# A recommendation tower on one core: the third tile's interaction behind the last z products, the instruction sequences in another order

## The chip, the cores and the metric

The kernel runs on one core of a Trainium2 chip. The metric is the device time of one execution in microseconds. TensorE (PE) does the matmuls, VectorE (DVE) and ScalarE (ACT) the elementwise work, GpSimd (POOL) issues the gathers, SyncE (SP) issues most of the other transfers. Each engine works through its own list of instructions in the order in which the program gives them, and engines meet at semaphores.

## The reference

For 512 samples, 26 rows of 64 numbers are looked up in 26 tables; a dense input of 256 numbers goes with them. An interaction block and three layers follow (cut to what matters; NI is 33):

```python
e = jnp.stack([tbl_0[ids[:, 0]], ..., tbl_25[ids[:, 25]]], axis=1)
x = layer_norm(dense_t @ Wd.T, gd, bd)
y = layer_norm(jnp.einsum('bnd,ed->bne', sparse_t, Ws), gs, bs)
y = jnp.einsum('bne,pn->bep', y, Wsi)
y = layer_norm(y, gsi, bsi)
y = jnp.swapaxes(y, 1, 2)
T = jnp.concatenate([x[:, None, :], y], axis=1)
Z = jnp.einsum('bnd,bmd->bnm', T, T)
Zflat = Z[:, TRIL_I, TRIL_J]
out = layer_norm(Zflat @ Wl.T, gl, bl) * mask      # 512 wide, the first 384 kept
h = jnp.concatenate([z, r_dense_t], axis=1)
h = jnp.maximum(h @ W_top1 + b_top1, 0.0)
h = jnp.maximum(h @ W_top2 + b_top2, 0.0)
y = h @ W_top3
```

## The kernel before, in words

The batch is cut into 4 tiles of 128 samples (`TILES`). The table rows of a tile come in 26 indirect gathers of 128 rows, two (`h` 0 and 1) for each of 13 chunks. GpSimd issues all 104 in one list, tile after tile (line 445); `gathered[2c + h]` counts their landings.

The work on a tile up to its z products is cut into slots: slots 0 to 3 are tile 0, 4 to 7 tile 1, 8 to 11 tile 2, and 12 to 16 tile 3, whose last quarter is split in two half slots. In tile 3, slot 12 covers chunks 0 to 3, slot 13 chunks 4 to 6, slot 14 chunks 7 to 9, slot 15 chunks 10 and 11, slot 16 chunk 12. Each slot goes through one chain over three engines:

- `turn_pairs(s)` (PE, line 1204): waits for the slot's gathers and transposes each chunk into `ps_t`; `copy_emb` (ACT, 477) takes it to SBUF.
- `embed(s)` (PE, 1217) multiplies by the Gram matrix; `weigh_u`, `sum_u` (DVE, 890, 898), `std_u` (ACT, 484) and `scale_rows` (DVE, 905, 910) make the first norm.
- `mix_bank(s)` (PE, 1232) mixes 26 tables to 32; `copy_mix` (ACT, 492).
- `project_bank(s)` (PE, 1253, 1258) projects to 128; `square_bank`, `std_bank`, `copy_bank` (ACT, 499, 524, 531), `sum_bank`, `norm_bank` (DVE, 920, 932, 939) make the second norm.
- `z_step(s)` (PE, 1276) makes the products of each sample's items with one another. Three quarters of the result are copied out by ScalarE (`copy_z`, 508) and one by VectorE (952); in the last two slots they take half each. A z step waits for both copies of the slot before it, since they share the bank `ps_z` (the last slot uses `ps_j`).

When a tile's z rows are complete they are regrouped by 7 DMAs (line 431; for the last tile 4 on SP and 3 on ScalarE's queue, `regroup_z`, 517). Then `interact(i)` (PE, line 1308) multiplies them by the wide weight in 5 matmuls of 512 columns into one bank: `ps_m` for tiles 0 to 2, `ps_t` for tile 3. `count_out`, `std_out`, `norm_out` make the norm over the 512 outputs (for tile 3 in three slices, `norm_last`), `turn_out(i)` (1330) transposes the result, `scale_z` applies gain and bias. The three top layers of tiles 0 and 1 are done together (`layer_1_pair` in two halves, line 1384; `layer_2_pair`, 1393; `layer_3_pair`, 1400, with `add_dense_pair`, `relu_pair`, `relu_2_pair`, `copy_y_pair`). Those of tile 2 are `layer_1(2)` (1408), `add_dense_1(2)` (1005), `relu_1(2)` (559), `layer_2(2)` (1416), `relu_2(2)` (603), `layer_3(2)` (1423), `copy_y(2)` (608). Those of tile 3 are `turn_last` (1335), `scale_last`, `seed_last` (1342), `layer_1_last` in two halves (1352), `layer_2_last` (1362), `layer_3_last` (1370).

`keep_busy_t`, `keep_busy_u` and `keep_busy_j` are fillers: one matmul of 240 columns whose result nobody reads.

The order of the work on PE, ACT and DVE is written out by hand, as a list of calls at the end of each engine's block. Before, PE's list has `interact(2)` between `mix_bank(15)` and `mix_bank(16)`, and both halves of `layer_1_pair` ahead of `turn_pairs(14)`.

Of the kernel before, what the change touches and what calls it, by code (L numbers as in the profile page):

```python
# [26 lines left out]
TILES = B // P  # L27
# [12 lines left out]
WIDE = 5  # L40
PAIR = 2
# [81 lines left out]
def build(nc, rows_at, tables, consts, dense, wl_slots, bsi_fold, w1, w2, y_out):  # L123
    with ExitStack() as ctx:  # L124
# [326 lines left out]
        def _(act):  # L451
# [162 lines left out]
            copy_ws()  # L614
            std_dense()
            take_dense_1(0)
            take_dense_1(1)
            copy_emb(0)
            copy_gram()
            std_u(0)  # L620
            take_dense_1(2)
            copy_mix(0)
            copy_emb(1)
            copy_emb(2)
            std_u(1)
            square_bank(0)
            std_bank(0)
            take_dense_1(3)
            scale_dense()
            copy_emb(3)  # L630
            std_u(2)
            std_u(3)
            copy_mix(1)
            scale_wl(0)
            scale_wl(1)
            square_bank(1)
            std_bank(1)
            copy_z(0)
            copy_mix(2)
            square_bank(2)  # L640
            copy_emb(4)
            scale_wl(2)
            copy_emb(5)
            copy_z(1)
            std_bank(2)
            copy_mix(3)
            std_u(4)
            square_bank(3)
            copy_emb(6)
            std_u(5)  # L650
            std_bank(3)
            scale_wl(3)
            copy_mix(4)
            copy_z(2)
            square_bank(4)
            std_bank(4)
            copy_emb(7)
            std_u(6)
            copy_mix(5)
            copy_z(3)  # L660
            std_u(7)
            square_bank(5)
            scale_wl(4)
            std_bank(5)
            copy_mix(6)
            copy_z(4)
            copy_emb(8)
            square_bank(6)
            std_bank(6)
            copy_z(5)  # L670
            copy_mix(7)
            std_u(8)
            square_bank(7)
            copy_emb(9)
            std_out(0)
            std_bank(7)
            copy_z(6)
            copy_mix(8)
            std_u(9)
            copy_z(7)  # L680
            copy_emb(10)
            copy_bank(8)
            square_bank(8)
            copy_mix(9)
            std_u(10)
            std_bank(8)
            scale_z(0)
            square_bank(9)
            copy_emb(11)
            copy_mix(10)  # L690
            copy_bank(9)
            std_bank(9)
            copy_z(8)
            std_out(1)
            std_u(11)
            square_bank(10)
            copy_bank(10)
            copy_emb(12)
            std_bank(10)
            copy_mix(11)  # L700
            scale_z(1)
            square_bank(11)
            std_u(12)
            copy_bank(11)
            copy_z(9)
            std_bank(11)
            copy_mix(12)
            copy_emb(13)
            copy_z(10)
            square_bank(12)  # L710
            copy_bank(12)
            relu_pair(0)
            std_u(13)
            copy_emb(14)
            copy_mix(13)
            std_bank(12)
            relu_pair(1)
            std_u(14)
            copy_z(11)
            square_bank(13)  # L720
            relu_2_pair()
            copy_emb(15)
            copy_bank(13)
            std_bank(13)
            copy_mix(14)
            copy_z(12)
            copy_emb(16)
            std_u(15)
            copy_y_pair()
            square_bank(14)  # L730
            copy_bank(14)
            std_bank(14)
            std_u(16)
            copy_mix(15)
            copy_z(13)
            copy_mix(16)
            std_out(2)
            square_bank(15)
            square_bank(16)
            copy_bank(15)  # L740
            std_bank(15)
            std_bank(16)
            copy_z(14)
            scale_z(2)
            copy_z(15)
            copy_z(16)
            regroup_z(3)
            relu_1(2)
            std_out(3)
            relu_2(2)  # L750
            scale_last(0)
            scale_last(2)
            copy_y(2)
            relu_1_last(0)
# [5 lines left out]
        def _(dve):  # L760
# [248 lines left out]
            centre_ws()  # L1009
            centre_wsi()  # L1010
            scale_ws()
            dense_stats()
            place_wsi(0)
            clear_pads()
            weigh_u(0)
            sum_u(0)
            take_sc()
            place_wsi(1)
            scale_rows(0)
            dense_norm()  # L1020
            place_wsi(2)
            split_bias()
            weigh_u(1)
            sum_u(1)
            scale_rows(1)
            sum_bank(0)
            place_x(0)
            norm_bank(0)
            weigh_u(2)
            sum_u(2)  # L1030
            scale_rows(2)
            place_wsi(3)
            weigh_u(3)
            sum_dense()
            sum_u(3)
            take_sums()
            sum_bank(1)
            take_dense_sum()
            norm_bank(1)
            scale_rows(3)  # L1040
            copy_z(0)
            sum_bank(2)
            weigh_u(4)
            place_x(1)
            sum_u(4)
            norm_bank(2)
            copy_z(1)
            weigh_u(5)
            scale_rows(4)
            sum_u(5)  # L1050
            sum_bank(3)
            norm_bank(3)
            scale_rows(5)
            weigh_u(6)
            copy_z(2)
            sum_u(6)
            sum_bank(4)
            place_x(2)
            norm_bank(4)
            weigh_u(7)  # L1060
            sum_u(7)
            copy_z(3)
            scale_rows(6)
            sum_bank(5)
            scale_rows(7)
            norm_bank(5)
            copy_z(4)
            take_const()
            sum_bank(6)
            weigh_u(8)  # L1070
            norm_bank(6)
            copy_z(5)
            sum_u(8)
            scale_rows(8)
            count_out(0)
# [589 lines left out]
```

## Time and profile before

| | |
|---|---|
| median of 3 runs | 178.25 us (178.07 to 178.46) |
| the profiled execution | 178.26 us |
| its span (first to last instruction) | 176.4 us |
| mean granted TensorE clock | 0.961 |
| PE busy | 146.4 us, 83% of the span |
| DVE / ACT busy | 113.8 / 90.4 us |
| POOL busy | 101.8 us |

The span is what lies between the first and the last instruction of the trace; the time of an execution is somewhat longer than its span. Busy time is an average over stages: GpSimd issues gathers through the first three quarters of the span and nothing behind them, while PE has its longest waits in the first quarter. Starts and durations of PE's rows are such that the end of a matmul is modelled and may lie a little behind the start of the next; the step from one start to the next is the time that PE took.

### The profile page before, as it was taken

The numbers are of one execution on the slowest core, as the hardware profiler recorded it, in microseconds if no ns is written. First come the engines' busy times: TensorE is split into PE (matmuls) and PEld (weight loads), VectorE is DVE, ScalarE is ACT, GpSimd is POOL, SyncE is SP. The second block draws the span as 40 slices with busy tenths as digits, with TensorE's granted clock in tenths as the row PEclk, the third lists the DMA queues.
The fourth block names the chain that finished last, engine by engine and source line by source line (L and its number), as shares of the span: only waits on it lengthen the run. The fifth ranks groups of instructions, "written<-read, shape, count | busy, mean of one in ns | idle before, by whom it ended". The sixth has DMA issues, their size and how long they took to land.

```text
span 176.4 us, 4513 instructions
## 1 busy us (share of the span) xinstructions
PE 146.4 (83%) x1777; PEld 95.8 (54%) x1777; DVE 113.8 (65%) x242; ACT 90.4 (51%) x188; POOL 101.8 (58%) x108
## 2 busy tenths in 40 slices
PE   0197662797998987979998989999999999686994
PEld 0054351245463856746647656478777665573683
DVE  1706797128556598897588798698758596931310
ACT  3003330244165837485647877479936984931142
POOL 2777777777777777777777777777777000000000
PEclk9999997559998799999999999999999999999999
DMA  5712554314333111113110231111111200021000
GB/s 165 303 30 55 137 120 80 96 46 135 88 89 84 33 25 33 31 43 85 29 30 22 51 81 33 23 26 24 33 26 41 63 4 0 4 48 31 0 0 0
DMA packets 6624, 9.92 MB, mean 56 GB/s; under 512 B 2659, under 2 KB 3379, under 8 KB 6502
## 3 DMA queue, kind: packets, MB, share of 16 engines
q1 hardware_dynamic: 3226, 6.16, 12.1%
q0 software_dynamic: 3328, 3.41, 8.8%
q8 instruction: 14, 0.23, 0.5%
q10 hardware_dynamic: 50, 0.06, 0.2%
q14 instruction: 6, 0.05, 0.1%
HBM read 8.32 MB, written 0.00 MB: 47 GB/s over the span
## 4 chain that ended last, share of the span: by engine, by line
POOL 53%; issue 18%; PE 18%; DMA 4%; DVE 3%; SPq 1%; ACT 1%; POOLq 1%; DVEq 0%
POOL emb L445 53%; PE ps_t L1308 3%; PE ps_m L1308 2%; PE ps_m L1393 2%; PE ps_j L1232 2%; PE ps_p L1258 2%; DMA z_qp<-z_rows 1%; DMA emb<-in_tables,row_index 1%; SPq L431 1%; DMA rows_sb<-in_rows_at 1%; PE ps_u L1217 1%; DVE z_rows L952 1%; PE ps_p L1352 1%; POOLq L124 1%; PE ps_z L1276 1%
## 5 line engine op out<-in xcount | busy, mean ns | idle before, releaser
L445 POOL DMA_INDIRECT emb<-in_tables,row_index x104 | 101.6, 976 | 34.2 <-issue 31.4
L920 DVE TENSOR_REDUCE p_var<-sq_p 128x32 f32<-128x1024 f32 (+1 forms) x17 | 19.6, 1154 | 8.6 <-ACT sq_p L499 8.3
L1232 PE MATMUL ps_j<-wsi_c,rows_n 128*128 128x192 f32 (+4 forms) x130 | 21.4, 307 | 2.4 <-DVE rows_n L910 2.4
L508 ACT ACTIVATE z_rows<-ps_z,consts_sb 32x264 f32<-32x264 f32 (+1 forms) x47 | 21.9, 466 | 2.4 <-PE ps_z L1276 1.9
L1232 PEld LDWEIGHTS ps_j<-wsi_c,rows_n 128*128 128x128 f32 x130 | 19.4, 190 | 6.4 <-DVE rows_n L910 4.8
L499 ACT ACTIVATE sq_p<-ps_p 128x1024 f32<-128x1024 f32 (+1 forms) x16 | 16.0, 1001 | 9.2 <-PE ps_p L1258 9.0
L1258 PE MATMUL ps_p<-mix,ws_g 64*128 64x512 f32 (+1 forms) x64 | 18.8, 666 | 0.0
L1217 PE MATMUL ps_u<-gram,emb_t 64*128 64x64 f32 x208 | 15.3, 280 | 3.7 <-ACT gram L458 1.5
L1217 PEld LDWEIGHTS ps_u<-gram,emb_t 64*128 64x128 f32 x208 | 13.3, 189 | 9.0 <-ACT emb_t L477 5.6
L890 DVE TENSOR_TENSOR prod<-ps_u,emb 128x384 f32<-128x384 f32 (+3 forms) x17 | 9.6, 564 | 9.3 <-PE ps_u L1217 9.0
L1276 PE MATMUL ps_z<-items 128*32 128x33 f32 x992 | 13.5, 202 | 2.1 <-ACT z_rows L508 1.1
L1276 PEld LDWEIGHTS ps_z<-items 128*32 128x32 f32 x992 | 11.3, 112 | 7.0 <-issue 4.2
L1204 PE MATMUL ps_t<-consts_sb,emb 128*128 128x128 f32 x52 | 10.2, 295 | 5.2 <-DMA emb<-in_tables,row_index 5.2
L477 ACT COPY emb_t<-ps_t 128x384 f32<-128x384 f32 (+3 forms) x17 | 8.2, 485 | 11.5 <-PE ps_t L1204 11.4
L1308 PE MATMUL ps_m<-wl_sb,z_qp 128*128 128x512 f32 x30 | 13.6, 601 | 0.0
L492 ACT COPY mix<-ps_j 128x512 f32<-128x512 f32 (+1 forms) x17 | 9.5, 557 | 6.1 <-PE ps_j L1232 5.8
L1204 PEld LDWEIGHTS ps_t<-consts_sb,emb 128*128 128x128 f32 x52 | 6.6, 148 | 9.1 <-issue 7.1
L939 DVE TENSOR_TENSOR items<-ps_p,p_rstd 128x512 f32<-128x512 f32 x16 | 10.3, 686 | 0.3
L484 ACT ACTIVATE u_std<-u_var,eps_sb 128x6 f32<-128x6 f32 (+3 forms) x17 | 5.0, 297 | 10.1 <-DVE u_var L898 10.0
L910 DVE TENSOR_TENSOR rows_n<-emb,u_rstd 128x384 f32<-128x384 f32 (+3 forms) x17 | 9.6, 566 | 0.6
L939 DVE TENSOR_TENSOR items<-emb,p_rstd 128x512 f32<-128x512 f32 (+1 forms) x16 | 9.8, 655 | 0.3
L898 DVE TENSOR_REDUCE u_var<-prod 128x6 f32<-128x384 f32 (+3 forms) x17 | 9.5, 560 | 0.5
(163 smaller groups left out, 199.4 us busy)
## 6 DMA issues: line engine op xcount, KB each, us to landing
emb<-in_tables,row_index POOLq DMA_INDIRECT x104, 2.5
w_sb<-in_w SPq DMA_DIRECT2D x3, 256.0 KB
consts_sb<-in_consts SPq DMA_DIRECT2D x1, 663.0 KB, 4.2
dense_wd<-in_dense SPq DMA_DIRECT2D x1, 640.0 KB, 5.3
w_sb<-in_w SPq DMA_DIRECT2D x1, 512.0 KB, 6.4
w_sb<-in_w SPq DMA_DIRECT2D x4, 128.0 KB
wl_sb<-in_wl_slots SPq DMA_DIRECT2D x1, 320.0 KB
z_qp<-z_rows SPq DMA_DIRECT2D x4, 80.0 KB
```

The source lines that it names most:

```text
L445: pool.indirect_dma_start(out=emb[:, i, c, h, :], out_offset=None, in_=tables, in_offset=bass.IndirectOffsetOnAxis(ap=row_index[:, at:at + ...
L499: nc.scalar.activation(sq_p[:, :, squares(s)], from_banks, ACT.Square, scale=float(PR) ** -0.5).then_inc(bank_squared, 1)
L508: last = nc.scalar.activation(into, came, ACT.Copy, scale=rows_scale)
L890: nc.vector.tensor_tensor(prod[:, 0:hi - lo], ps_u[:, :, 0:D * (hi - lo)].rearrange("p h (c d) -> p c h d", d=D), emb[:, i, lo:hi], ALU.mu ...
L920: nc.vector.tensor_reduce(p_var[:, s % 2, 0:HALF * n].rearrange("p (h s) -> p h s", h=HALF), sq_p[:, :, squares(s)].rearrange("p h (s q) - ...
L939: last = nc.vector.tensor_tensor(items[:, i % 2, at:at + n, 2:IW], (p_copy[:, h, 0:PR * n] if copied(s) else p_bank(s, h)).rearrange("p (s ...
L1204: nc.tensor.transpose(ps_t[:, P * (c - lo):P * (c - lo + 1)], emb[:, i, c].rearrange("p h d -> p (h d)"), eye_sb[:]).then_inc(pair_turned, 1)
L1217: mm = nc.tensor.matmul(ps_u[:, h, D * c:D * c + D], emb_t[half, s % 2, c, :], gram[half, :], start=True, stop=True)
L1232: mm = nc.tensor.matmul(out[:, o0:o0 + nb, :], rows_n[:, i % 2, c].rearrange("p h d -> p (h d)"), wsi_c[:, SPC * c + b0:SPC * c + b0 + nb, :],
L1258: mm = nc.tensor.matmul(p_bank(s, h), ws_g[half, :], mix[half, s % 2, 0:PR * n], start=False, stop=True, skip_group_check=True)
L1276: mm = nc.tensor.matmul(z_bank(s)[PR * j:PR * j + PR, g * NZ:(g + 1) * NZ], items[:, i % 2, b, 2:IW], items[:, i % 2, b, 0:NZ], start=True ...
L1308: mm = nc.tensor.matmul(o_bank(i)[:], z_qp[0:FILLED, i, c].rearrange("p j g -> p (j g)"), wl_sb[0:FILLED, c, :], start=(c == 0), stop=(c = ...
```

## The change

The three written lists (PE, ACT, DVE) get another order. SP's and POOL's lists are untouched. `interact` gets an argument `part`, so that its five matmuls can be issued one by one; its waits stand at part 0 and its signal at the last.

```diff
-            def interact(i):
+            def interact(i, part=None):
+                if not part:
                     if i == 0:
                         ...
-                for c in range(WIDE):
+                for c in range(WIDE) if part is None else (part,):
                     mm = nc.tensor.matmul(o_bank(i)[:], z_qp[0:FILLED, i, c].rearrange("p j g -> p (j g)"),
                                           wl_sb[0:FILLED, c, :], start=(c == 0), stop=(c == WIDE - 1))
-                mm.then_inc(o_ready, 1)
+                if c == WIDE - 1:
+                    mm.then_inc(o_ready, 1)
```

PE's list from `turn_pairs(13)` on, before and after, read along the lines:

```
before:
turn_pairs(13), z_step(10), project_bank(12), embed(13), z_step(11), layer_1_pair(1)
turn_pairs(14), mix_bank(13), embed(14), project_bank(13), layer_2_pair
turn_pairs(15), mix_bank(14), embed(15), z_step(12)
turn_pairs(16), layer_3_pair, project_bank(14), embed(16), z_step(13), mix_bank(15), interact(2)
mix_bank(16), project_bank(15), project_bank(16), z_step(14), keep_busy_t x2, turn_out(2)
z_step(15), z_step(16), seed_last(0), seed_last(1), layer_1(2)
interact(3), layer_2(2), turn_last(0), turn_last(1), turn_last(2), layer_3(2)
layer_1_last(0), layer_1_last(1), layer_2_last(0), layer_2_last(1), layer_3_last

after:
turn_pairs(13), interact(1, 1), mix_bank(12), interact(1, 2), embed(13), z_step(10)
interact(1, 3), project_bank(12), interact(1, 4)
turn_pairs(14), mix_bank(13), z_step(11), embed(14), turn_out(1), project_bank(13)
turn_pairs(15), layer_1_pair(0), embed(15), mix_bank(14)
turn_pairs(16), z_step(12), project_bank(14), embed(16), mix_bank(15), layer_1_pair(1)
mix_bank(16), z_step(13), project_bank(15), project_bank(16), layer_2_pair
z_step(14), layer_3_pair, z_step(15), z_step(16), interact(2, 0) to interact(2, 4)
seed_last(0), keep_busy_t, turn_out(2)
interact(3), layer_1(2), turn_last(0), seed_last(1), turn_last(1), turn_last(2), layer_2(2)
layer_1_last(0), layer_3(2), layer_1_last(1), layer_2_last(0), layer_2_last(1), layer_3_last
```

The other two lists at their ends:

```
ACT before: ... std_bank(16), copy_z(14), scale_z(2), copy_z(15), copy_z(16), regroup_z(3),
            relu_1(2), std_out(3), relu_2(2), scale_last(0), scale_last(2), copy_y(2),
            relu_1_last(0), relu_1_last(1), ...
ACT after:  ... std_bank(16), relu_2_pair, copy_z(14), copy_y_pair, copy_z(15), copy_z(16), regroup_z(3),
            std_out(2), scale_z(2), std_out(3), scale_last(0), relu_1(2), scale_last(2), relu_2(2),
            relu_1_last(0), copy_y(2), relu_1_last(1), ...
DVE before: ... norm_bank(14), scale_rows(16), count_out(2), norm_out(2), sum_bank(15), sum_bank(16),
            copy_z(14), norm_bank(15), norm_bank(16), copy_z(15), copy_z(16), add_dense_1(2),
            count_out(3), rstd_last, norm_last(0), norm_last(1), norm_last(2), scale_last, relu_2_last
DVE after:  ... norm_bank(14), sum_bank(15), copy_z(13), sum_bank(16), norm_bank(15), copy_z(14),
            norm_bank(16), copy_z(15), copy_z(16), count_out(2), norm_out(2),
            count_out(3), rstd_last, norm_last(0), norm_last(1), add_dense_1(2), norm_last(2), ...
```

Further up, the same calls stand in another order on all three engines. Among them: `interact(0)` moves from between `embed(8)` and `project_bank(7)` to between `project_bank(9)` and `z_step(8)`, `interact(1)` from behind `embed(11)` to five places from behind `project_bank(11)` on, and `fold_sums`, `fold_const` and the five `scale_wl` come later. Nine fillers become five: `keep_busy_u(2)`, `keep_busy_u(4)`, `keep_busy_j(5)`, `keep_busy_u(8)` and one `keep_busy_t(17)`.

## Rows read from the trace of the kernel before

**Rows 1.** The chain of waits: start us, duration us, what.
```profile
127.16 2.40 DMA emb<-in_tables,row_index
...
158.34 2.48 DMA z_qp<-z_rows
```

**Rows 2.** Busy time by stretch: length, each engine's busy us, granted PE clock, DMA.
```profile
26.50:45.00 18.50, 12.97 (x60) 6.24 (x57) 9.75 (x26) 5.02 (x11) 14.24 (x15) 0.72 0.36 88
...
129.84:154.85 25.01, 23.52 (x371) 16.08 (x370) 18.37 (x41) 18.91 (x43) 5.11 (x5) 1.00 0.09 23
```

**Rows 3.** GpSimd in order of time: start, duration, line, operation, idle time before.
```profile
119.17 0.94 POOL L445 DMA_INDIRECT emb<-in_tables,row_index  x1 [0.30 <-issue]
...
127.16 0.95 POOL L445 DMA_INDIRECT emb<-in_tables,row_index  x1 [0.30 <-issue]
...
132.41 0.95 POOL L445 DMA_INDIRECT emb<-in_tables,row_index  x1 [0.30 <-issue]
```

**Rows 4.** PE in order of time, up to the last z products.
```profile
126.38 2.86 PE L1384 MATMUL ps_m<-emb,w_sb 128*128 128x256 f32 x12
...
129.70 0.30 PE L1204 MATMUL ps_t<-consts_sb,emb 128*128 128x128 f32 x1 [0.25 <-DMA emb<-in_tables,row_index]
129.84 1.29 PE L1232 MATMUL ps_j<-wsi_c,rows_n 128*128 128x128 f32 x8
...
133.26 3.72 PE L1393 MATMUL ps_m<-dense_wd,w_sb 128*128 128x256 f32 x16
136.82 0.38 PE L1204 MATMUL ps_t<-consts_sb,emb 128*128 128x128 f32 x2
...
143.79 4.51 PE L1308 MATMUL ps_m<-wl_sb,z_qp 128*128 128x512 f32 x10
...
150.42 0.77 PE L1276 MATMUL ps_z<-items 128*32 128x33 f32 x64
151.11 1.08 PE L1320 MATMUL ps_t<-d,consts_sb 128*128 128x240 f32 x4
152.03 0.49 PE L1330 MATMUL ps_m<-consts_sb,o_hat 128*128 128x128 f32 x3
...
154.46 0.46 PE L1276 MATMUL ps_j<-items 128*32 128x33 f32 x32 [0.38 <-DVE items L939]
```

**Rows 5.** PE in order of time, behind the last z products.
```profile
156.67 2.84 PE L1408 MATMUL ps_m<-z_t,w_sb 128*128 128x128 f32 x24
160.96 4.53 PE L1308 MATMUL ps_t<-wl_sb,z_qp 128*128 128x512 f32 x10 [1.44 <-DMA z_qp<-z_rows]
165.32 1.95 PE L1416 MATMUL ps_m<-h_t,w_sb 128*128 128x128 f32 x16
167.47 0.65 PE L1335 MATMUL ps_u<-consts_sb,o_hat 128*128 128x128 f32 x2 [0.20 <-DVE o_hat L987]
...
168.37 0.60 PE L1423 MATMUL ps_m<-h_t,consts_sb 128*1 128x128 f32 x4
168.89 1.60 PE L1352 MATMUL ps_p<-z_t,w_sb 128*128 128x128 f32 x12
170.34 1.50 PE L1352 MATMUL ps_z<-z_t,w_sb 128*128 128x128 f32 x12
```

**Rows 6.** ScalarE in order of time.
```profile
137.02 0.84 ACT L569 ACTIVATE bsi_fold_sb<-ps_m,consts_sb 128x256 f32<-128x256 f32 x2 [1.16 <-PE ps_m L1393]
...
152.10 1.43 ACT L508 ACTIVATE z_rows<-ps_z,consts_sb 32x264 f32<-32x264 f32 x3
...
155.35 0.74 ACT L508 ACTIVATE z_rows<-ps_j,consts_sb 32x132 f32<-32x132 f32 x2
...
160.28 0.63 ACT L559 ACTIVATE h_t<-x_hat 128x512 f32<-128x512 f32 x1 [4.19 <-DVE x_hat L1005]
```

**Rows 7.** VectorE in order of time.
```profile
149.81 0.68 DVE L966 TENSOR_SCALAR o_hat<-ps_m,o_mv,o_rstd 128x384 f32<-128x384 f32 x1
...
159.55 0.69 DVE L1005 TENSOR_TENSOR x_hat<-ps_m,d 128x512 f32<-128x512 f32 x1 [3.63 <-PE ps_m L1408]
```

More of the change, by code:

```diff
@@ L716, in _ @@
[L716 to L729, printed above, removed]
+            copy_mix(13)
+            scale_z(1)
+            std_u(14)
+            std_bank(12)
+            square_bank(13)
+            copy_emb(15)
@@ L1497, in _ @@
+            project_bank(8)
+            turn_pairs(11)
+            z_step(7)
+            mix_bank(10)
+            embed(11)
             project_bank(9)
-            mix_bank(10)
-            turn_pairs(11)
+            interact(0)
             z_step(8)
-            embed(11)
-            interact(1)
+            turn_pairs(12)
             project_bank(10)
-            z_step(9)
-            turn_out(1)
-            turn_pairs(12)
             mix_bank(11)
             embed(12)
+            turn_out(0)
@@ L1509, in _ @@
+            z_step(9)
             project_bank(11)
-            layer_1_pair(0)
+            interact(1, 0)
+            turn_pairs(13)
+            interact(1, 1)
             mix_bank(12)
-            turn_pairs(13)
+            interact(1, 2)
+            embed(13)
             z_step(10)
+            interact(1, 3)
             project_bank(12)
-            embed(13)
-            z_step(11)
-            layer_1_pair(1)
+            interact(1, 4)
             turn_pairs(14)
             mix_bank(13)
+            z_step(11)
@@ L1520, in _ @@
             embed(14)
+            turn_out(1)
             project_bank(13)
[L1522 removed]
             turn_pairs(15)
+            layer_1_pair(0)
+            embed(15)
             mix_bank(14)
[L1525 removed]
+            turn_pairs(16)
             z_step(12)
[L1527 to L1528 removed]
             project_bank(14)
             embed(16)
+            mix_bank(15)
+            layer_1_pair(1)
+            mix_bank(16)
             z_step(13)
[L1532 removed]
@@ L1542, in _ @@
-            z_step(16)
-            seed_last(0)
+            interact(3)
+            layer_1(2)
+            turn_last(0)
             seed_last(1)
-            layer_1(2)
-            interact(3)
-            layer_2(2)
-            turn_last(0)
             turn_last(1)
             turn_last(2)
+            layer_2(2)
+            layer_1_last(0)
             layer_3(2)
-            layer_1_last(0)
             layer_1_last(1)
```

404 lines of the change are left out of this document (203 added, 201 removed).

## The prediction

> **What bounds the kernel now.** I read four views. The first is the chain of waits. Up to the gather issued at 127.16 it is GpSimd's indirect gathers, one every 1.25 us; behind that gather's landing (2.40 us) it is nearly all TensorE up to the last z products, and then the regrouping DMA, whose last transfer takes 2.48 us to land [rows 1]. The reader is to see two owners of the time: a stream of 104 gathers that no other engine can hurry, and behind it TensorE's list. The second view is the busy time by stretch. Between 129.84 and 154.85 TensorE is busy 23.52 of 25.01 us at the full granted clock [rows 2]. So in this stretch whatever TensorE does between a gather's landing and the last z product counts in full.
>
> The third view is GpSimd's order of time. What PE may do is gated by landings. `turn_pairs(13)` needs the gather issued at 119.17, `turn_pairs(14)` that of 127.16, `turn_pairs(15)` (chunk 11, second half) that of 132.41 [rows 3]. With some 2.5 us to landing, from the 2.40 of rows 1, the last of these is there at 134.9. The fourth view is PE's own order of time [rows 4]. It stood 0.25 us at `turn_pairs(14)` for a landing, so it had caught up with the gathers there. It came to `turn_pairs(15)` at 136.82, some 1.9 us late, because `layer_2_pair` (133.26 to 136.82, 3.56 us) stood in front. From 129.84 to 151.11 it had no wait. Then come two fillers, `turn_out(2)`, a wait, and the last z products, which end at about 154.85.
>
> **Part 1, the work ahead of the last z products.** The rewritten order takes out of the stretch behind `turn_pairs(14)`: `interact(2)` (4.51 by its row; matmul rows overlap the next by 0.16, as 133.26 + 3.72 against 136.82 shows, so 4.35), the two fillers at 151.11 and `turn_out(2)`. But it puts into the same stretch what before lay ahead of it: both halves of `layer_1_pair` (2.86 - 0.16 = 2.70 each), `z_step(11)` (0.69, the step from 150.42 to 151.11) and `turn_out(1)` (0.4, by the 0.49 of 152.03) [rows 4]. All of these now wait for a gather that did not stand before them.
>
> The sum: 21.27 gap-free us (129.84 to 151.11) - 4.35 + 5.40 + 0.69 + 0.4 + 0.8 for `z_step(15)` and `z_step(16)` (two times 0.4, the row of 154.46) = 24.2 us from the end of `turn_pairs(14)` to the end of `z_step(16)`. By itself that ends at 154.0.
>
> `turn_pairs(15)` cuts in. Ahead of it stand mix 13, embed 14 and project 13 (in one run from 129.84 to 133.26, 3.42), `z_step(11)` 0.69 and `turn_out(1)` 0.4: 4.5 us, so PE is there at 134.35 and waits for 134.9. Behind it 24.2 - 4.5 = 19.7 us are left: the last z product can't end before 134.9 + 19.7 = 154.6. Before it was 154.85. So the 4.35 us of `interact(2)` are taken out and 5.4 us of `layer_1_pair` are put in their place, and the last z products come no earlier.
>
> Does PE arrive in time at `turn_pairs(14)`? Between `turn_pairs(13)` and it stand four fifths of `interact(1)` (3.5), mix 12, embed 13 and project 12 (3.4, as the same three in 129.84 to 133.26) and a z step 0.7: 7.6 us against 127.16 - 119.17 = 8.0 us of gathers [rows 3, 4]. It fits with 0.4 to spare. This is also why the fewer fillers (five for nine) and the rewritten order of the first 100 us bring nothing: PE then waits for gathers instead. I put these edits at 0, covered by the gathers; if the cover goes (PE behind by more than the 0.4 here and the 0.5 at `turn_pairs(15)`) each further us of stall is a us of the end. GpSimd's and SP's queues are in the same order as before.
>
> **Part 2, the waits around the last z products.** `layer_2_pair` now stands between project 16 and `z_step(14)`, and covers the squaring and norm of slots 15 and 16. It ends 2.45 us before the unstalled end of `z_step(16)`, at 152.15. Behind it ScalarE has `relu_2_pair` (0.84) ahead of `copy_z(14)` (three activations, 1.43) [rows 6], and `z_step(15)` needs the bank that this copy frees: 152.15 + 0.1 + 0.8 + 1.43 + 0.1 = 154.6, against 153.8 without the wait. That adds 0.8: `z_step(16)` ends at 155.4. `copy_y_pair` then stands ahead of the last two copies on ScalarE (two times 0.74, the row of 155.35). They end at about 156.7; before, 155.35 + 0.74 = 156.1. The regrouping took from there to 160.96, 4.87 us, so it lands at 161.6 now. Bounds: if `z_step(15)` doesn't wait, 0.8 less; if the slots' norms on VectorE come late behind the moved `add_dense_pair` and the projections wait for them, up to 2 us more, somewhat over the 1.5 us by which PE's busy time misses the stretch in rows 2.
>
> **Part 3, the third tile behind the z products.** From the start of `interact(2)` at 143.79 to the end of its norm (149.81 + 0.68) were 6.70 us [rows 4, 7]. Now it starts at 155.4, behind `z_step(16)`: the norm is done at 162.1, and `turn_out(2)`, which stands ahead of `interact(3)` in PE's queue, at 162.6. The regrouping (161.6) is no longer what `interact(3)` waits for; `turn_out(2)` is. It starts at 162.6 instead of 160.96: +1.65. The 4.35 us of the moved product themselves lie in the regrouping's shadow; what sticks out is the VectorE, ScalarE and PE steps after them.
>
> **Part 4, the layers of tile 2 beside those of tile 3.** Before, `layer_1(2)` (2.84 at 156.67) lay in the regrouping's shadow, `layer_2(2)` (1.95 at 165.32) in that of the last norm, and only `layer_3(2)` stood in the open, between the starts 168.37 and 168.89 [rows 5]. Now `layer_1(2)` is behind `interact(3)`: 162.6 + 4.35 + 2.8 = 169.75, while the first slice of the last norm would have allowed `turn_last(0)` at 162.6 + 6.5 = 169.1 (before: 160.96 to 167.47). Then `layer_2(2)` needs `add_dense_1(2)` (0.69) and the relu (0.63) [rows 6, 7], with 0.1 to 0.2 between each two: 171.4. The seed, the turns and the scales of tile 3 fit in that wait. `layer_2(2)` takes 1.8 to 173.2, `layer_1_last(0)` 1.45 (168.89 to 170.34, starting right behind the `layer_3(2)` of 168.37) to 174.65, `layer_3(2)` 0.5 to 175.2. There `layer_1_last(1)` starts. Before it started at 170.34. From it to the end nothing changes.
>
> **The sum.** 175.2 - 170.34 = +4.9 us; with 0.15 for the small releases that I left out, +5.0. The profiled run took 178.26 us, 1.86 more than its span of 176.4, and the median of the three is 178.25, so the profile is a fair base. Forecast: 183.3 us. Term by term: +0.55 for `z_step(16)` at 155.4 instead of 154.85, +1.1 more until `interact(3)`, +3.3 in the layers.
>
> **A rule weighed.** What the trace shows of the clock: in 26.5 to 45, where PE stood in waits for gathers, the granted clock was 0.72, a part of the stretch at 1.2 instead of 2.4 GHz; behind 129.84 it was 1.00 [rows 2]. The Trainium skill, "TensorE: Matmul & The Clock Gate", section "The HAM clock gate", says that the throttled state is the default and that activity lifts it. By that rule an order with fewer fillers and more waits for gathers may run slower where the sum above takes the full clock; by the rows behind 129.84, where the list is dense, it doesn't. The trace agrees with the rule in the early stretch and shows no case for the late one. The rival below is priced from rows alone.
>
> **Rivals.**
> 1. *Stalls of ScalarE and VectorE behind the gate.* The order packs squares, copies, relus and norms of slots 13 to 16 with the pair's layers; each is a link that can make PE wait. For it: PE's waits of 0.25 at 129.70 and 1.5 before the last z products in the list of before [rows 4]. Against: it had none from 129.84 to 151.11. Price 1.5 to 3 us more: 185.5.
> 2. *The clock falls between 60 and 130.* A stretch like 26.5 to 45 costs 18.5 x 0.28 = 5.2 us of PE work [rows 2]. Ahead of the gate about 1 to 3 us of it are absorbed in waits, which leaves 185.5 to 187; behind the gate it would count in full, 188.5.
> 3. *PE's sum decides, faster.* If the gathers did not gate, the z products would come earlier by 4.35 (`interact(2)`), 0.9 (fillers), 0.4 (`turn_out(2)`) and 1.5 of wait: 147.7, and with the 27.9 us that I count from there (183.3 - 155.4) the time is 175.6. For it: 94% busy in rows 2. Against: it needs `turn_pairs(15)` at 128.0, and its gather is only issued at 132.41 [rows 3]. It decides from the point where the gate would come 5 us sooner.
> 4. *An even exchange.* The layers pack better into the tail than I have it: `layer_2(2)` and the turns hide in VectorE's and ScalarE's steps, and the wait at `z_step(15)` doesn't appear. Taking 0.8 and 1.8 off, and the 0.65 of `layer_1(2)` over the norm, gives 180.0. Against: `layer_2(2)` stands ahead of `layer_1_last(0)` in the queue.
>
> **How the numbers follow.** Forecast 0.64 (its own range 181.9 to 184.8), rival 1 0.15, rival 2 0.06, rival 3 0.06, rival 4 0.09. The range is 181.4 to 186.0: it leaves out rival 3, most of rival 4 and the upper ends of 1 and 2, under 0.2 together. This kernel's measurement tells 0.2% (0.36 us) from no change. Faster: rival 3 and 0.01 of rival 4; same: 0.03 of rival 4, where its packing and a somewhat earlier landing come together; slower: the rest, 0.90.
>
> **What would show it.** Part 1: in the profile after, PE waits for a gather's landing at `turn_pairs(15)` at about 134.9, and `z_step(16)` ends within 154 to 156.5. Part 2: `z_step(15)` waits for ScalarE's z_rows. Part 3: the ps_t products of L1308 start at about 162.6, released by `turn_out(2)` and not by the DMA. Part 4: `layer_1_last(0)` starts some 10.6 us behind `interact(3)`, where it was 7.9. The forecast is wrong if the last z product ends below 153.5, which would mean that the gathers run faster, or if the stretch behind it is not longer than before by 3 us.

## The result and the profile after

The changed kernel takes 183.7 us (median of 4 runs, 183.06 to 183.87) against 178.36 us before (median of 4). The ratio is 1.0298, with a 95% interval of 1.0265 to 1.0332: 3% slower. Now and then one execution is over 1.5% longer than the fastest of its kernel (the kernel before: 181.92 us, one of its four); the medians here count such executions, the ratios leave them out. The profiled execution took 183.66 us with a span of 181.9 us, 5.5 us more than the 176.4 of before.

The page of the changed kernel (busy us and share of the span; below, busy tenths and granted clock in 40 slices):

```profile
PE 148.2 (81%) x1769; PEld 96.8 (53%) x1769; DVE 113.1 (62%) x242; ACT 91.0 (50%) x188; POOL 101.0 (56%) x108
...
PE   0098299967997098729888999999999999969895
...
PEclk9999759999999759966999999999999999999999
```

PE did as much work as before (148.2 against 146.4 us busy), in a longer span. The clock row has dips at 59 to 68 and 77 to 86 us, at and behind PE's waits for gathers; the kernel before had 1.00 over 60 to 100. It had its own dips earlier: 0.72 in 26.5 to 45 [rows 2], where the changed kernel had 0.98, and 0.89 in 45 to 60, where the changed kernel had 1.00.

Where the 5.5 us went is read in PE's own order of time, changed kernel (start, duration, line, tiles, count, idle time before with what ended it), beside [rows 4, 5]:

```profile
122.83 0.30 PE L1204 MATMUL ps_t<-consts_sb,emb 128*128 128x128 f32 x1 [0.36 <-DMA emb<-in_tables,row_index]
...
130.83 0.49 PE L1204 MATMUL ps_t<-consts_sb,emb 128*128 128x128 f32 x3
131.16 1.24 PE L1232 MATMUL ps_j<-wsi_c,rows_n 128*128 128x128 f32 x8
...
135.69 0.44 PE L1204 MATMUL ps_t<-consts_sb,emb 128*128 128x128 f32 x2
135.97 2.76 PE L1387 MATMUL ps_m<-emb,w_sb 128*128 128x256 f32 x12
...
143.71 2.81 PE L1387 MATMUL ps_m<-emb,w_sb 128*128 128x256 f32 x12
...
149.33 3.72 PE L1396 MATMUL ps_m<-dense_wd,w_sb 128*128 128x256 f32 x16
152.98 0.77 PE L1276 MATMUL ps_z<-items 128*32 128x33 f32 x64
153.98 1.02 PE L1403 MATMUL ps_m<-bsi_fold_sb,consts_sb 128*1 128x256 f32 x4 [0.24 <-ACT bsi_fold_sb L569]
155.34 0.46 PE L1276 MATMUL ps_z<-items 128*32 128x33 f32 x32 [0.34 <-DVE items L939]
155.65 0.46 PE L1276 MATMUL ps_j<-items 128*32 128x33 f32 x32
156.04 4.56 PE L1310 MATMUL ps_m<-wl_sb,z_qp 128*128 128x512 f32 x10
...
162.85 0.55 PE L1333 MATMUL ps_m<-consts_sb,o_hat 128*128 128x128 f32 x3 [1.41 <-DVE o_hat L966]
163.23 4.46 PE L1310 MATMUL ps_t<-wl_sb,z_qp 128*128 128x512 f32 x10
167.52 2.84 PE L1411 MATMUL ps_m<-z_t,w_sb 128*128 128x128 f32 x24
...
171.81 2.05 PE L1419 MATMUL ps_m<-h_t,w_sb 128*128 128x128 f32 x16
173.70 1.50 PE L1355 MATMUL ps_p<-z_t,w_sb 128*128 128x128 f32 x12
175.13 0.60 PE L1426 MATMUL ps_m<-h_t,consts_sb 128*1 128x128 f32 x4
175.66 1.60 PE L1355 MATMUL ps_z<-z_t,w_sb 128*128 128x128 f32 x12
```

The reader is to see two things. First, between the last tile's last gathers and the last z product PE is as full as before, with the two halves of the pair's first layer (135.97 and 143.71) and its second (149.33) in it, and the z products end at 156.04 instead of 154.85: +1.2 us, although the 4.35 us of the third interaction are gone from there. Second, from there to the end of the span it is 181.9 - 156.04 = 25.86 us, where it was 176.4 - 154.85 = 21.55: +4.3 us. Together 5.5.

The chain of waits of the changed kernel (start us, duration us, what) says the same from the other side. It leaves the gathers already at 118.79, runs over PE alone to 153, and the regrouping DMA, which was on it in [rows 1], is gone. In its place stand the third tile's norm and turn, `layer_1(2)`, its sum on VectorE, and the last slice of tile 3's norm (L987) with its turn, which queue behind that sum:

```profile
118.79 3.90 DMA emb<-in_tables,row_index
...
156.11 4.50 PE ps_m L1310 x10
160.64 0.71 DVE o_stats L957
...
162.11 0.69 DVE o_hat L966
162.85 0.55 PE ps_m L1333 x3
...
167.69 2.69 PE ps_m L1411 x24
170.40 0.69 DVE x_hat L1005
171.09 0.33 DVE o_hat L987
171.47 0.33 PE ps_p L1338
```

### The profile page after: what moved, and what is told of

The parts are those of the page before. It is cut to its first block, busy times and chain, and to the rows that moved or that the text cites. A ratio compares the mean times of both kernels' runs of the same rounds, so it can differ in the third digit from the quotient of the medians.

```text
span 181.9 us, 4497 instructions
## 1 busy us (share of the span) xinstructions
PE 148.2 (81%) x1769; PEld 96.8 (53%) x1769; DVE 113.1 (62%) x242; ACT 91.0 (50%) x188; POOL 101.0 (56%) x108
## 4 chain that ended last, share of the span: by engine, by line
POOL 48%; PE 28%; issue 16%; DMA 3%; DVE 2%; ACT 1%; POOLq 0%
POOL emb L445 48%; PE ps_m L1310 5%; PE ps_m L1387 3%; PE ps_j L1232 3%; PE ps_t L1310 2%; PE ps_z L1276 2%; DMA emb<-in_tables,row_index 2%; PE ps_p L1258 2%; PE ps_m L1396 2%; PE ps_m L1411 1%; PE ps_u L1217 1%; PE ps_m L1419 1%; DMA rows_sb<-in_rows_at 1%; PE ps_z L1355 1%; PE ps_p L1355 1%
## 5 line engine op out<-in xcount | busy, mean ns | idle before, releaser
L1204 PE MATMUL ps_t<-consts_sb,emb 128*128 128x128 f32 x52 | 11.8, 301 | 15.9 <-DMA emb<-in_tables,row_index 15.9
L1232 PE MATMUL ps_j<-wsi_c,rows_n 128*128 128x192 f32 (+4 forms) x130 | 23.6, 328 | 0.9 <-ACT mix L492 0.8
L1232 PEld LDWEIGHTS ps_j<-wsi_c,rows_n 128*128 128x128 f32 x130 | 21.2, 205 | 4.5 <-issue 3.7
L1217 PEld LDWEIGHTS ps_u<-gram,emb_t 64*128 64x128 f32 x208 | 13.8, 196 | 5.9 <-issue 4.6
L1217 PE MATMUL ps_u<-gram,emb_t 64*128 64x64 f32 x208 | 15.8, 287 | 0.9 <-ACT emb_t L477 0.7
L1310 PE MATMUL ps_m<-wl_sb,z_qp 128*128 128x512 f32 x30 | 14.6, 612 | 0.0
L1181 PE MATMUL ps_p<-dense_wd,w_sb 128*128 128x512 f32 x8 | 5.7, 848 | 8.6 <-DMA w_sb<-in_w 8.6
```

What stands on the lines that cost most here:

```text
L1204: nc.tensor.transpose(ps_t[:, P * (c - lo):P * (c - lo + 1)], emb[:, i, c].rearrange("p h d -> p (h d)"), eye_sb[:]).then_inc(pair_turned, 1)
L1217: mm = nc.tensor.matmul(ps_u[:, h, D * c:D * c + D], emb_t[half, s % 2, c, :], gram[half, :], start=True, stop=True)
L1232: mm = nc.tensor.matmul(out[:, o0:o0 + nb, :], rows_n[:, i % 2, c].rearrange("p h d -> p (h d)"), wsi_c[:, SPC * c + b0:SPC * c + b0 + nb, :],
L1310: mm = nc.tensor.matmul(o_bank(i)[:], z_qp[0:FILLED, i, c].rearrange("p j g -> p (j g)"), wl_sb[0:FILLED, c, :], start=(c == 0), stop=(c = ...
```

## The experiments

My theory: (a) the layers of tiles 0 and 1, put behind the gathers' gate, take the place of the interaction that left, so the z products end no earlier; (b) the ending costs some 4.3 us more, because the layers of tile 2 no longer lie in the waits of tile 3. Rivals: the move behind the z products is what costs, whatever stands ahead; the halved clock; waits of ScalarE and VectorE.

### The ending alone

The lists of before, with the ending of the changed kernel; both `layer_1_pair` and `layer_2_pair` stay ahead.

```diff
 PE, list of before:
             mix_bank(15)
-            interact(2)
             mix_bank(16)
             project_bank(15), project_bank(16), z_step(14)
-            keep_busy_t(17) x2, turn_out(2)
             z_step(15), z_step(16)
+            interact(2, 0) ... interact(2, 4), and the rest as in the changed kernel
```

> The kernel before with only its ending rewritten as in the changed kernel: interact(2) and turn_out(2) behind z_step(16), layers of tile 2 beside those of tile 3; both halves of layer_1_pair and layer_2_pair stay where they were. My account (the exposed layers cost about 4.3 us, the 5.4 us of layer_1_pair put behind the gate the rest): interact(2) gone from ahead of the z products lets project_bank(16) end 4.35 us earlier, the norm of the last slots allows z_step(16) to end at about 150.5, and with the 25.9 us that the changed kernel takes from there the span is 176.4, the time 178.2 us (177.5 to 179.0), no change. Rival A (moving the third interaction behind the z products costs its 5 us whatever stands ahead): 183 us. Rival B (the head was never the bound, PE's sum is): the saved 4.35 us show and the layers pack: below 176.5 us.

Measured: 185.3 us (184.25 to 187.36; before, on the same chip, 178.67), ratio 1.0331 (1.029 to 1.0372). My number missed by 7 us, and rival A's was nearer. The trace says why. PE in order of time, this kernel:

```profile
143.23 0.98 PE L1232 MATMUL ps_j<-wsi_c,rows_n 128*128 128x64 f32 x6
147.47 1.33 PE L1232 MATMUL ps_j<-wsi_c,rows_n 128*128 128x128 f32 x4 [3.26 <-DVE rows_n L910]
...
156.34 6.38 PE L1310 MATMUL ps_m<-wl_sb,z_qp 128*128 128x512 f32 x10
```

and VectorE in order of time, the same kernel:

```profile
143.55 1.22 DVE L920 TENSOR_REDUCE p_var<-sq_p 128x32 f32<-128x1024 f32 x1
...
145.72 1.30 DVE L939 TENSOR_TENSOR items<-emb,p_rstd 128x512 f32<-128x512 f32 x2
146.93 0.16 DVE L905 RECIPROCAL u_rstd<-u_std 128x2 f32<-128x2 f32 x1
147.13 0.29 DVE L910 TENSOR_TENSOR rows_n<-emb,u_rstd 128x128 f32<-128x128 f32 x1
```

`mix_bank(16)` needs slot 16's scaled rows, and on VectorE these stand behind all of slot 14's second norm. Before, the third interaction filled that time on PE (143.79 to 148.13); in the changed kernel the second half of `layer_1_pair` does, with `scale_rows(16)` ahead of slot 14's sum and norm on VectorE. With neither, PE stood 3.26 us, and its clock went to the lower level (granted 0.50 in 150 to 157): the four mix matmuls at 147.47 took 1.33 us instead of the 0.66 that they took before, and the product that takes 4.5 us at 2.4 GHz took 6.38, of which a part ran at the lower level. So the kernel mixes my claim with two further costs, and decides nothing yet.

### The ending alone, with the cover restored

Slot 16's first norm moves ahead of slot 14's second, and three fillers stand ahead of `z_step(15)`:

```diff
 DVE, on the kernel above:
             sum_u(16)
+            scale_rows(16)
             sum_bank(14), copy_z(13), norm_bank(14)
-            scale_rows(16)
 ACT:
             square_bank(14)
+            std_u(16)
             copy_bank(14)
-            std_bank(14), std_u(16), copy_mix(15), copy_z(13), copy_mix(16)
+            copy_mix(15), std_bank(14), copy_mix(16), copy_z(13)
 PE:
             z_step(14)
+            keep_busy_t(17) x3
             z_step(15)
```

> The ending-alone kernel again (third interaction behind z_step(16), the pair's layers where they were before), but slot 16's first norm no longer stands behind slot 14's second on VectorE and ScalarE (scale_rows(16) ahead of sum_bank(14), std_u(16) ahead of copy_bank(14)), and three more fillers stand ahead of z_step(15). The last run's 185.3 us had PE 3.26 us in a wait for rows_n of slot 16, and the granted clock 0.83 and 0.75 behind it. My account: with that wait gone and the clock held, the z products end at 151 to 152, the exposed layers of tile 2 cost 4.3, and the time is about 179.3 us (178.5 to 180.3). Rival (the ending costs its 5 us or more by itself, wherever the z products end): 183 us or above.

Measured: 180.66 us (179.45 to 181.82), before 178.48; ratio 1.0149 (1.0104 to 1.0195). The median lies 0.4 above my range, but the rival's 183 is excluded: by the ratios (1.0331 and 1.0149) some 3 us came back against the version without the cover, by the medians 4.6. The profiled execution is the fastest of the four (179.45); why the others took 0.6 to 2.4 us more isn't shown. PE in order of time, this kernel:

```profile
144.39 0.73 PE L1232 MATMUL ps_j<-wsi_c,rows_n 128*128 128x128 f32 x4 [0.93 <-ACT mix L492]
...
151.80 4.56 PE L1310 MATMUL ps_m<-wl_sb,z_qp 128*128 128x512 f32 x10
...
158.99 4.46 PE L1310 MATMUL ps_t<-wl_sb,z_qp 128*128 128x512 f32 x10
```

The z products end at 151.8, 3.05 us ahead of before and 4.24 ahead of the changed kernel. From there to the end of the span (177.6 us) are 25.8 us: the same 25.86 as in the changed kernel and 4.3 more than before. That isolates (b): in these traces the ending costs 4.3 us wherever it starts. And it puts (a) at up to 4.2 us: so much earlier do the z products end when the pair's layers and the first part of the list stay as they were. The two are not separated here; how much the first part can have of it is worked out below, from PE's arrival at the gate.

### A third of the pair's layer, in both kernels

```diff
 layer_1_pair:
-                    for c in range(ZK):
-                        mm = nc.tensor.matmul(..., start=(c == 0), stop=(c == ZK - 1))
+                    for c in range(1):
+                        mm = nc.tensor.matmul(..., start=True, stop=True)
```

In the changed kernel:

> The changed kernel with two thirds of the contraction of layer_1_pair left out (4 matmuls of 12 columns blocks stay: only c = 0), so 1.8 us of PE work less in each half, 3.6 in all. My account: in the changed kernel this work lies behind the gather gate and on the path, so the time falls by 3 to 3.6 us, to about 180.3 us. Rival (ScalarE and VectorE, or the last gathers, set the last z products): under 1.5 us less, above 182.2.

Measured: 181.79 us (180.98 to 182.69), 1.9 us less; it lies between the two. The first row of PE's below shows what held the rest back, the second where the z products ended:

```profile
143.58 0.76 PE L1232 MATMUL ps_j<-wsi_c,rows_n 128*128 128x128 f32 x4 [0.71 <-DVE rows_n L910]
...
153.36 4.56 PE L1310 MATMUL ps_m<-wl_sb,z_qp 128*128 128x512 f32 x10
```

From the start of `turn_pairs(15)` (134.85) to the end of the z products (153.36) are 18.5 us, against 20.35 in the changed kernel: of the 3.6 us that were left out 1.85 show. The rest became waits: the 0.71 here for slot 16's norm, 0.21 for a copy of slot 15's embeddings, and shorter ones. So the pair's work is on the path there, but it hides the chains of slots 15 and 16 as well; about half of it is worth its time. From 153.36 to the end of this span (179.2) are 25.8 us once more.

In the kernel before:

> The kernel before with the same two thirds of layer_1_pair left out. My account: there both halves lie ahead of turn_pairs(14), which waited for a gather, so the 3.6 us become waiting for gathers: 178.1 to 178.4 us, no change. Rival (PE's sum decides everywhere): 174.8 us.

Measured: 182.62 us as the median of 4, but one execution took 177.78 and three 182.4 to 183.3. That is no basis for a verdict: the one short execution is about 1 us under the kernel before (178.67), and of the 58 executions of the kernel before in all measurements three took 181 us or more as well. The trace is of one of the long ones. PE in order of time, and below it the busy time of two stretches (length, PE, PEld, DVE, ACT, POOL, clock, DMA):

```profile
127.38 0.30 PE L1204 MATMUL ps_t<-consts_sb,emb 128*128 128x128 f32 x1 [0.32 <-DMA emb<-in_tables,row_index]
130.00 0.45 PE L1204 MATMUL ps_t<-consts_sb,emb 128*128 128x128 f32 x1 [2.31 <-DMA emb<-in_tables,row_index]
130.24 2.31 PE L1232 MATMUL ps_j<-wsi_c,rows_n 128*128 128x128 f32 x8
...
136.50 5.11 PE L1393 MATMUL ps_m<-dense_wd,w_sb 128*128 128x256 f32 x16
```

```profile
120.00:130.00 10.00, 6.78 (x164) 5.05 (x164) 8.36 (x14) 7.13 (x14) 7.56 (x9) 0.96 0.14 29
130.00:155.00 25.00, 25.00 (x236) 16.64 (x236) 13.95 (x29) 14.78 (x32) 4.59 (x5) 0.81 0.10 22
```

The work that was left out became a wait for the gather (2.31 us), behind it the mix took 2.31 us instead of 1.29 [rows 4], and the granted clock of 130 to 155 was 0.81 instead of 1.00. That the wait made the clock fall is argued from the order in this one trace, not shown: one of the four executions of the same kernel was not long. Three fillers went into the wait:

```diff
+            keep_busy_t(14) x3
             turn_pairs(14)
```

> The kernel before with two thirds of layer_1_pair's contraction left out, as in the earlier run, and three fillers (1.5 us) ahead of turn_pairs(14), so that PE doesn't stand 2.3 us idle there. My account (the work left out lay ahead of the gather's gate and is worth nothing itself, and what made that run 182.6 us in most executions was the halved clock behind the wait): 177.8 to 178.6 us in all executions. Rival (the time lost there has another cause than the clock): 182 us again.

Measured: 178.48 us (177.84 to 179.06, 10 runs), before 178.48; ratio 1.001 (0.9988 to 1.0033). As expected, no change. PE's work ahead of the gate is 2.1 us shorter here (3.6 less, 1.5 of fillers more), and its trace still shows the gather as what releases `turn_pairs(14)`, with a wait of 1.48 us where there were 0.25 [rows 4]:

```profile
130.31 0.30 PE L1204 MATMUL ps_t<-consts_sb,emb 128*128 128x128 f32 x1 [1.48 <-DMA emb<-in_tables,row_index]
```

So PE work ahead of the gate is worth nothing there. The granted clock was 1.00 from 80 to the end. None of the 10 executions was long, against three of four without the fillers; that is what fillers holding the clock would give, but the two kernels were measured on different chips, and the count is small.

### The halved clock in the changed kernel

```diff
+            keep_busy_t(6) x6
             turn_pairs(6)
...
+            keep_busy_t(8) x6
             turn_pairs(8)
```

> The changed kernel with 6 fillers each ahead of turn_pairs(6) and turn_pairs(8), into the two waits for gathers (58 to 63.5 and 76 to 81 us) behind which the granted clock fell. If the halved clock made PE come late to turn_pairs(14) (130.83, landing about 129.4): clock above 0.95 in 60 to 100, PE waits for the gather at turn_pairs(14) again, time 182.6 us (1.1 less). If PE's lateness there comes from elsewhere: 183.7 us. If the clock were the main cause of the 5 us: below 181 us.

Measured: 183.03 us (182.74 to 183.51), ratio 1.0255 (1.0224 to 1.0286), 0.7 us under the changed kernel. That PE reaches `turn_pairs(14)` earlier is as expected: at 129.70 instead of 130.83. But the intervals of the two ratios (1.0265 to 1.0332 for the changed kernel) overlap, the clock held in 60 to 80 (1.00 against 0.79) and not in 80 to 100 (0.83), where a wait of 2.12 us remained, and PE had no wait at 129.70.

Nor are the 1.1 us earlier all the clock's. The changed kernel with a third of the pair's layer has the same list up to there, no fillers, and nearly the same dips (0.84 and 0.82), and it was at `turn_pairs(14)` at 129.99. First the arrival in that kernel, then in this one:

```profile
129.99 0.49 PE L1204 MATMUL ps_t<-consts_sb,emb 128*128 128x128 f32 x3
```

```profile
129.70 0.49 PE L1204 MATMUL ps_t<-consts_sb,emb 128*128 128x128 f32 x3
```

What sets the changed kernel's trace apart is the gather that landed late, 3.90 us behind its issue at 118.79. In the other two the chain of waits has no gather behind 78 us; this is the last one in the kernel with the fillers (77.54 in the other):

```profile
77.46 2.46 DMA emb<-in_tables,row_index
```

From there to the z products it runs over PE, with some steps of ScalarE and VectorE. What all of this can be worth is bounded by the gate. The changed kernel's gather for `turn_pairs(15)`:

```profile
131.96 0.95 POOL L445 DMA_INDIRECT emb<-in_tables,row_index  x1 [0.30 <-issue]
```

With 2.5 us to landing it was there at about 134.45, and PE came at 135.69. So the halved clock, the late gather, the fewer fillers and the new order of the first part together cost at most 1.2 us in the profiled execution, of the span's 5.5 (an estimate from these rows). Which of them has how much of it isn't shown, and it differs between executions: in the profiled one of the kernel with shortened layers below, 184.13 us, a gather of slot 12 landed 4.08 us behind its issue at 110.82, and PE came to `turn_pairs(15)` at 136.29, 2.2 us behind its gate.

### The layers of tile 2, in both kernels

```diff
 layer_1 and layer_2:
-                    for c in range(ZK):          # layer_1
+                    for c in range(1):
-                    for c in range(HK):          # layer_2
+                    for c in range(1):
```

In the changed kernel:

> The changed kernel with two thirds of layer_1(2)'s contraction and three quarters of layer_2(2)'s left out (8 records instead of 24 and 4 instead of 16: 1.9 and 1.4 us less of PE work). My account (in the changed kernel's ending both stand in the open, layer_1(2) by about 0.6 and layer_2(2) in full): 1.8 us less, 181.9 us. Rival (what the ending costs is waiting on ScalarE and VectorE, not PE's work): under 0.7 us less.

Measured: 182.32 us (181.5 to 184.13), 1.4 us less, between the two but nearer to mine; the ratio, 1.0202 (1.0162 to 1.0242), lies clear of the changed kernel's. In the kernel before (with three fillers ahead of `interact(3)`):

> The kernel before with the same parts of layer_1(2) and layer_2(2) left out, and three fillers ahead of interact(3) so that PE doesn't stand idle behind the shorter layer. My account (there layer_1(2) lies in the regrouping's shadow and layer_2(2) in the last norm's): 178.3 us, no change. Rival (they count there too): 176.6 us or below.

Measured: 179.55 us (178.44 to 180.26), ratio 1.0068 (1.0027 to 1.0109): no gain, rather a loss. So the same work counts in the changed ending and not in the one before, as (b) has it. The test is full for `layer_2(2)`; of `layer_1(2)`'s 1.9 us the fillers put 1.5 back in the same place, so that it lies in a wait there is read from the 1.44 us that PE stood behind it before [rows 5]. The sizes are blurred by the clock once more: in the profiled execution of the first kernel (span 182.3) the first half of the last layer 1 ran behind the shortened ones and took longer:

```profile
172.06 1.22 PE L1419 MATMUL ps_m<-h_t,w_sb 128*128 128x128 f32 x4
173.08 2.60 PE L1355 MATMUL ps_p<-z_t,w_sb 128*128 128x128 f32 x12
```

2.60 us for what takes 1.50 at the full clock; this execution is also the longest of its four. Why the second kernel is 1 us slower than before in most of its executions is open: its profiled execution has `interact(3)` at 161.28, 0.3 late, and the full clock.

### Versions of the kernel before that use the waits

First a single edit, `copy_bank(15)` left away, since nobody needs the bank that it frees:

> The kernel before without copy_bank(15): slot 15's norm reads the bank itself, which nobody needs until seed_last(0). ScalarE is busy without a gap from 150.5 to 156.1 before, so its last copies end 0.45 us earlier and the regrouping with them: 177.9 us (-0.25%). Rival (VectorE's norm of slot 16 sets it): no change, 178.3.

Measured: 178.41 us, ratio 1.0001 (0.9978 to 1.0024): no change, as the rival had it. PE's wait for the last slot's items was the same 0.38 us as in [rows 4].

Then a version built from the two traces: the pair's layers ahead of the gate, the third interaction in pieces.

```diff
 PE, list of before:
             mix_bank(15)
-            interact(2)
+            interact(2, 0), interact(2, 1)
             mix_bank(16), project_bank(15), project_bank(16), z_step(14)
-            keep_busy_t(17) x2, turn_out(2)
+            interact(2, 2), interact(2, 3), interact(2, 4)
             z_step(15), z_step(16)
-            seed_last(0), seed_last(1), layer_1(2)
+            seed_last(0), keep_busy_t(17) x2, seed_last(1), keep_busy_t(17), turn_out(2)
+            keep_busy_t(17) x2, layer_1(2)
             interact(3), layer_2(2), ...
 scale_z(2) on DVE instead of ACT, scale_rows(16) and std_u(16) early, count_out(2) ahead of copy_z(15),
 norm_out(2) behind copy_z(16), norm_bank(15) ahead of copy_z(14), no copy_bank(15), some ACT calls in another order
```

> A version made from what the two traces show: the pair's layers ahead of the gate as before; two parts of interact(2) cover slot 16's norm, three stand between z_step(14) and z_step(15), where PE waited or ran fillers; turn_out(2) and layer_1(2) ahead of interact(3), so that the layers keep their places in the waits; scale_z(2) on VectorE, which is idle there; no copy_bank(15). z_step(16) ends at 152 to 152.5 instead of 154.85, interact(3) starts some 7.2 us later, at 159.3 to 160 instead of 160.96: 176.7 us (176.0 to 178.0). If layer_1(2) comes later than that or the clock falls in the waits: no faster than before.

Measured: 177.85 us (177.03 to 178.81, 12 runs), ratio 0.9968 (0.9946 to 0.9991): faster, by a third of what I wrote. `z_step(16)` ended at 153.6, not 152.5, and `interact(3)` started at 160.95, since VectorE ended its copies at 155.5. One copy moved to ScalarE:

```diff
 js(s):
-            if s >= SLOTS - 2:
+            if s >= SLOTS - 1:
                 return (0, 1), (2, 3)
             return (0, 1, 2), (3,)
```

> The version of the last call (parts of interact(2) in the waits around the last z products, 177.85 us against 178.48) with slot 15's four copies split three to ScalarE and one to VectorE instead of two and two. There VectorE finished its copies at 155.5 and ScalarE at 155.1, because the count of the third tile's outputs stands on VectorE ahead of them. Evened out they end 0.4 us earlier, and the regrouping and layer_1(2) with them: 177.4 us. If interact(3) is bound by neither: no change, 177.85.

Measured: 177.36 us (176.45 to 178.1, 12 runs), before 178.52; ratio 0.9937 (0.9914 to 0.9959). That is the number I expected, but the intervals of the two versions overlap, so the gain of the second over the first isn't clear of noise. PE in order of time, this kernel:

```profile
152.31 0.46 PE L1281 MATMUL ps_j<-items 128*32 128x33 f32 x32 [0.52 <-DVE items L937]
...
156.92 2.95 PE L1416 MATMUL ps_m<-z_t,w_sb 128*128 128x128 f32 x24 [0.33 <-DVE z_t L978]
159.70 4.46 PE L1315 MATMUL ps_t<-wl_sb,z_qp 128*128 128x512 f32 x10
```

`interact(3)` starts at 159.70 instead of 160.96, right behind `layer_1(2)`: this version is faster than the kernel before by 0.6% and than the changed one by 3.5%. It changes several things at once; which of them gives the 0.6% wasn't tested one by one.

## Why the prediction was right, and where not

**The forecast.** 183.3 us; measured 183.7. Of the span's 5.5 us I had 0.55 in the end of the z products (measured 1.2) and 4.4 behind them (measured 4.3).

**Part 1, the sum.** From the end of `turn_pairs(14)` to the end of `layer_2_pair`, 24.2 - 2.45 = 21.75 us were forecast; it is 152.98 - 131.16 = 21.82, and its new terms are near their sizes too (the pair's halves 2.68 and 2.64 us for 2.70, `z_step(11)` 0.70 for 0.69, `turn_out(1)` 0.48 for 0.4). The exchange of `interact(2)` for `layer_1_pair` is shown by the two kernels with a third of that layer: leaving 3.6 us of it out gives 1.9 us behind the gate and nothing ahead of it.

**Part 1, the gate: a step that missed.** I forecast that PE waits for the gather at `turn_pairs(15)`, at 134.9. The gather was there at about 134.45; PE came at 135.69 and waited for nothing. At `turn_pairs(14)` it was late as well, at 130.83. Two terms were wrong. The work between `turn_pairs(13)` and it took 122.97 to 130.83, 7.86 us instead of 7.6 (7.95 and 8.12 in the two other traces), and it started some 1.3 us behind the 119.17 + 2.5 that I had counted from. And I had put the fewer fillers and the new order of the first 100 us at nothing, "covered by the gathers". In two other traces of that order the last gather on the chain was issued at 77.5 us, and PE was 1.2 to 1.4 us behind the gate at `turn_pairs(14)` there too; in the changed kernel's own trace one late landing came on top. So in the changed order PE's list bounds from well ahead of slot 13. Without the lateness the z products would end at about 154.8 (an estimate, 156.04 - 1.2), where they ended before; the 4.3 us of the ending stay. That the total came so near is luck in part: the lateness is 1.2 us, but the gathers themselves were 0.45 us earlier than I had them (131.96 against 132.41).

**Part 2, the wait at `z_step(15)`.** 0.8 us forecast from ScalarE's copies. PE's starts slip by 0.7 us there: some 0.3 ahead of `layer_3_pair`, which waits for `relu_2_pair` and which I had not listed, and 0.4 ahead of `z_step(15)`. The profile puts the second down to VectorE's items, but by the program `z_step(15)` needs slot 15's items (VectorE's row at 152.47) and the copies of slot 14; the items of 154.60 are slot 16's and end at 155.36, after it started. What it needs last is ScalarE's copy, which ends at 155.25, 0.1 ahead of its start at 155.34:

```profile
153.82 1.43 ACT L508 ACTIVATE z_rows<-ps_z,consts_sb 32x264 f32<-32x264 f32 x3
```

So the mechanism is the one forecast.

**Part 2, the cover of slot 16.** I treated `interact(2)` as pure PE time. It also hid slot 16's norm. The forecast was not hurt, since the second half of `layer_1_pair` stands in the same place, but the expectation for the ending alone was, by 7 us.

**Part 3.** `interact(3)` released by `turn_out(2)` and not by the DMA: as forecast, 163.23 - 156.04 = 7.2 us behind the z products (forecast 162.6 - 155.4 = 7.2; before 6.1).

**Part 4.** `layer_1_last(0)` came 10.47 us behind the start of `interact(3)` (forecast 10.6, before 7.9), its second half at 175.66 (forecast 175.2). One link was not as I had it. I let the turns of tile 3 fit in the wait for the relu. In the trace `turn_last(2)` (171.47) waits for the last slice of the norm, which VectorE does behind the sum of `layer_1(2)`, and ends at 171.8 together with the relu; so shortening the relu alone would not bring `layer_2(2)` forward. The mechanism as a whole is shown by the ending alone, 25.8 us again, and by the shortened layers of tile 2.

**The rivals.** The stalls of ScalarE and VectorE behind the gate (rival 1) came to the 0.7 us of part 2, which the forecast had counted. The second rival's event happened (0.79 in 60 to 80, 0.86 in 80 to 100), but not its price of 2 us and more: with everything else ahead of the gate the clock has at most the 1.2 us by which PE came late. That the clock would be lost where a wait opens late in the list, as in the profiled executions of three experiments, I had not forecast.

## What to carry to other kernels

Work moved behind a wait counts only from the last external event on: sum the list from the last landing to the end, before and after, and see what went in as well as what went out. A long product can be the cover of another engine's chain; before it is moved, look up what its successors in the list were waiting for. When the ending of a pipeline has waits, try to fill them with pieces of the long product and leave the short dependent layers where they were: a version that does this, with some moves on the other engines, gained 0.6% here, while moving the product as a whole cost 1.5% with the pair's layers left in place and slot 16's norm moved up, and 3% with the rest of this change. A stretch that gathers cover in the order of before need not be covered in another order.

## What the runs showed of the hardware

PE's clock was lower behind waits, and the rows give the price. In the changed kernel waits of 2.31 and 2.54 us for gathers follow one another up to 63.5 us, and the granted clock of 63.5 to 68 was 0.50. In the kernel with the ending alone four mix matmuls behind a wait of 3.26 us took 1.33 us instead of 0.66. In the profiled execution of the kernel before with a third of the pair's layer, one of its three long ones, the instructions from mix 13 to `turn_pairs(15)` took 11.2 us (130.24 to 141.44); with the fillers the same ones took 7.0 us (130.52 to 137.50): 4.2 us for one fall. A wait was not always followed by one: with waits of 1.22 and 1.48 us the granted clock stayed at 1.00. The Trainium skill, "TensorE: Matmul & The Clock Gate", section "The HAM clock gate", calls the throttled state the default, which activity lifts; these runs agree.

The gathers did not all take the same time to land: 2.3 to 5.3 us behind their issue in the changed kernel's trace, with a median of 2.5. The rate of issue (1.25 us) did not change behind the one that took 3.90.
